# TensorE's order in a step of a fused recommender kernel: transposes, half products and layer-1 matmuls interleaved one by one

### What does this kernel compute?

```python
X = X_sparse + offsets                                # 1024 rows, 26 fields
E = emb_tables[:, X, :]
A = jnp.transpose(E, (1, 0, 2, 3))                    # 1024 x 26 x 26 x 16
dnn = A.reshape(A.shape[0], DNN_IN)                   # DNN_IN = 10816
dnn = dnn + jax.nn.relu(X_dense @ dense_W.T + dense_b)
h = jax.nn.relu(_bn(dnn @ W1.T + b1, g1, beta1))      # H1 = 256
h = jax.nn.relu(_bn(h @ W2.T + b2, g2, beta2))        # H2 = 128
out = h @ Wout.T + bout
return jax.nn.sigmoid(fm1 + fm2 + out)                # fm2: products of pairs of fields of A
```

### What was edited?

In a step, the twelve matmuls of TensorE are the same and compute the same. Their order before was T0 D0 T1 D1 T2 L0 T3 L1 L2 L3 L4 L5 (T a transpose, D a half product, L a layer-1 matmul); it is now T0 D0 L0 T1 D1 L1 T2 L2 T3 L3 L4 L5. The waits stay with T0, D0 and L0, and the signals with D1, T3 and L5.

```diff
                 u, v = j + D_AHEAD, j + T_AHEAD
                 turns = 0 <= v < NU
-                if turns:
-                    transpose(v, 0)
-                if u < NU:
-                    dense_product(u, 0)
-                if turns:
-                    transpose(v, 1)
-                if u < NU:
-                    dense_product(u, 1)
-                if turns:
-                    transpose(v, 2)
+                for i in range(HALF):
+                    if turns:
+                        transpose(v, i)
+                    if u < NU and i < 2:
+                        dense_product(u, i)
+                    if j >= 0:
+                        layer1(j, i, i + 1)
                 if j >= 0:
-                    layer1(j, 0, 1)
-                if turns:
-                    transpose(v, 3)
-                if j >= 0:
-                    layer1(j, 1, 6)
+                    layer1(j, HALF, 6)
```

### What did one profiled run look like?

How to read it: one execution, slowest core, us unless ns; L and a number is a source line. 1 busy time by engine, 2 the same in 40 slices (tenths; PEclk the granted TensorE clock), 3 DMA queues, 4 the chain that set the end, 5 groups by cost and what they waited for, 6 DMA issues and landing times.

```text
span 377.0 us, 6689 instructions
## 1 busy us (share of the span) xinstructions
PE 357.8 (95%) x2108; PEld 277.3 (74%) x2108; DVE 230.7 (61%) x864; ACT 270.8 (72%) x532; POOL 213.5 (57%) x242
## 2 busy tenths in 40 slices
PE   0598999999999999999999999999999999999996
PEld 0366777877777877777777778777787777787754
DVE  2746454554554555556556666676776777777573
ACT  2886989788888778786778777677766676666423
POOL 5777777777765736757476767377673754000000
PEclk9999999999999999999999999999999999999999
DMA  7877977767766637756565666376666678000000
GB/s 214 253 246 214 306 230 224 193 187 211 220 187 184 195 96 212 210 138 196 146 192 160 186 202 176 96 223 196 166 172 170 146 168 167 5 2 2 0 2 0
DMA packets 22553, 61.23 MB, mean 162 GB/s; under 512 B 4816, under 2 KB 5198, under 8 KB 22520
## 3 DMA queue, kind: packets, MB, share of 16 engines
q0 software_dynamic: 13312, 44.42, 43.0%
q1 hardware_dynamic: 8796, 15.33, 13.6%
q10 hardware_dynamic: 412, 1.07, 1.1%
HBM read 59.98 MB, written 0.83 MB: 161 GB/s over the span
## 4 chain that ended last, share of the span: by engine, by line
PE 88%; DVE 4%; ACT 3%; DMA 3%; issue 1%; ACTq 0%; DVEq 0%
PE acc L706 65%; PE xps L655 11%; PE xps L683 10%; DMA kept<-d 2%; PE xps L686 2%; DMA dense<-d 1%; DVE stats L594 1%; ACT dense L381 1%; ACT xhi L407 1%; DVE xlo L532 1%; ACT xps L398 1%; PE xps L764 1%; ACT kept L348 0%; ACT kept L350 0%; DVE stats L620 0%
## 5 line engine op out<-in xcount | busy, mean ns | idle before, releaser
L321 POOL DMA_INDIRECT gath<-table,idx x208 | 206.4, 992 | 69.8 <-issue 58.5
L532 DVE TENSOR_TENSOR xlo<-xps,xhi 128x512 fp32r<-128x512 f32 (+1 forms) x170 | 117.5, 691 | 130.9 <-ACT xhi L407 130.4
L398 ACT ACTIVATE xps<-xps 128x512 f32<-128x512 f32 (+1 forms) x170 | 99.4, 585 | 79.4 <-PE xps L655 78.9
L706 PE MATMUL acc<-xhi,whi 128*128 128x512 f32 (+1 forms) x340 | 144.2, 424 | 0.0
L706 PE MATMUL acc<-xlo,whi 128*128 128x512 f32 (+1 forms) x340 | 143.3, 421 | 0.0
L706 PE MATMUL acc<-xhi,wlo 128*128 128x512 f32 (+1 forms) x340 | 134.4, 395 | 0.0
L683 PE MATMUL xps<-identr,gathr 128*128 128x128 f32 x624 | 129.1, 265 | 1.3 <-ACT xps L398 1.3
L407 ACT CAST xhi<-xps 128x512 fp32r<-128x512 f32 (+1 forms) x170 | 100.9, 594 | 2.4 <-PE xps L686 2.3
L683 PEld LDWEIGHTS xps<-identr,gathr 128*128 128x128 f32 x624 | 89.2, 143 | 9.7 <-issue 1.6
L655 PE MATMUL xps<-xd,dense 126*128 126x256 bf16 (+1 forms) x340 | 81.8, 288 | 15.0 <-DVE xd L471 12.3
L706 PEld LDWEIGHTS acc<-xlo,whi 128*128 128x128 f32 (+1 forms) x340 | 64.1, 189 | 19.7 <-issue 0.2
(11 more groups left out here) (69 smaller groups left out, 112.2 us busy)
## 6 DMA issues: line engine op xcount, KB each, us to landing
wraw<-w1t SPq DMA_DIRECT2D x43, 256.0 KB, 3.7
gath<-table,idx POOLq DMA_INDIRECT x208, 3.9
dense<-parts SPq DMA_DIRECT2D x27, 84.0 KB
parts<-dense SPq DMA_DIRECT2D x1, 803.9 KB, 5.8
dense<-d ACTq DMA_DIRECT2D x1, 535.9 KB, 5.1
kept<-d ACTq DMA_DIRECT2D x1, 504.0 KB
kept<-x SPq DMA_DIRECT2D x1, 504.0 KB
dense<-parts SPq DMA_DIRECT2D x3, 47.9 KB
```

The lines of the kernel that those rows point to most:

```text
L321: nc.gpsimd.indirect_dma_start(gath[:, f % NA, t, :], None, table, bass.IndirectOffsetOnAxis(ap=idx[:, f, t:t + 1], axis=0)).then_inc(gath ...
L398: nc.scalar.activation(xps[u % NPS][0:w, :], xps[u % NPS][0:w, :], ACT.Relu).then_inc(relu_done, 1)
L532: nc.vector.tensor_tensor(xlo[0:w, u % NXT, :], xps[u % NPS][0:w, :], xhi[0:w, u % NXT, :].bitcast(f32), ALU.subtract).then_inc(lo_done, 1)
L706: ins = nc.tensor.matmul(acc[t][g][:], weights, moving, start=(kt == 0 and term == 0), stop=(kt == NKT - 1 and term == 2))
```

### How fast was the old version?

| what | before |
|---|---|
| median of 3 runs | 379.47 us (378.9 to 379.67) |
| profiled execution, its time | 378.81 us |
| its span in the profile | 377.0 us |
| TensorE matmuls (PE) busy | 357.8 us, 95% |
| TensorE weight loads (PEld) busy | 277.3 us, 74% |
| ScalarE busy | 270.8 us, 72% |
| VectorE busy | 230.7 us, 61% |
| GpSimd busy | 213.5 us, 57% |
| chain that ended last | PE 88% of the span, DVE 4%, ACT 3%, DMA 3% |
| granted TensorE clock | 0.999 of full speed |

### What was expected?

The prediction took TensorE to bound the kernel: 379.5 us before, plus 0 for an unchanged step, plus 0.3 for early waits, gives 379.8 us. The range was 377.9 to 383.2 us.

### Faster or slower?

Run time went up by 0.53%.

The changed kernel takes 381.27 us (median of 10 runs, 379.89 to 382.6) and the kernel before 379.02 us (median of 10, 378.22 to 381.31). The ratio is 1.0053 with a 95% interval of 1.0031 to 1.0076, so the change makes the kernel slower by 1.2 to 2.9 us.

A forecast was written before the change was run, and what follows sets the result against it.

The forecast's parts named there:

- TensorE bounds the kernel, so a step costs the sum of its matmuls: TensorE, busy 95% of the span, has no idle time from 60 to 350 us; a step sums its twelve matmuls.
- The step has the same pairs as before, so its sum doesn't change: Each step, old and new: two T-D at 0.18, two T-L at 0.35, four single L at 0.23, 1.98 us.
- The rival: 0.01 us more on two matmuls in each step, giving 383 us: Half products don't quite hide layer-1 weight loads: 3.4 us over 168 steps; chance of slower 0.38.
- a transpose might be cheaper behind a layer-1 matmul: Transposes cheaper there than behind a half product would make it faster; ends show at most 0.01 us; chance of faster 0.2.
- The handoffs get tighter but keep 0.7 us: T3 releases xhi 0.46 us later, L0 starts 0.30 earlier; a late xlo's 1.45 us margin falls to about 0.7.
- 0.3 us more of early waits: TensorE's waits for xlo, 3 times and 2.7 us in all, were expected to cost 0.3 us more.

### Why the range held the time, and which terms of the prediction missed

**The main cause.** The changed kernel is slower by 0.53% (interval 0.31 to 0.76%; 381.27 against 379.02 us). The traces show two reasons of nearly the same size. First, a steady step of twelve matmuls goes from 1987.1 to 1992.0 ns, which makes 0.65 us over the 143 steps between about 61 us and the last 8 steps (12 of them, which transpose a tile of tails, hardly change). The new neighbours are half products of 256 columns with a layer-1 matmul right behind: such a matmul costs 235 to 236 ns instead of 232, twice in a step, as the product doesn't quite hide its weight load, and the rest of the step gives back about 2.5 ns. With the new order everywhere but in the last 8 steps the kernel was slower by 0.19% (0.04 to 0.34%). Second, the last 8 steps lose 0.55 us: 0.37 us in one wait of TensorE for a copy on ScalarE, and 0.14 us in two steps with narrow half products. With the new order in the last 8 steps alone the kernel was slower by 0.14% (0 to 0.28%), and the trace has the 0.5 us in those steps.

**TensorE bounds the kernel, so a step costs the sum of its matmuls.** This held: PE has no idle time from 60 to 350 us in either trace, and what was lost in steady steps was lost inside TensorE.

**The step has the same pairs as before, so its sum doesn't change.** This is the step that failed. The pairs of transpose and layer-1 matmul did cost nearly the same (346.6 and 341.7 ns before, 344.4 and 341.9 after), but the sum priced a layer-1 matmul behind a half product as one behind another layer-1 matmul, a neighbour that the old order never had. The old rows invited this: behind a transpose, the pair takes 344 ns in the mean, which is 112 more than the 232 of a layer-1 matmul by itself, and a half product lasts 126. By that the load should have fitted with 14 ns to spare. The runs showed 361 to 362 ns for a half product and its layer-1 matmul, 129 more than 232, and the same 361 ns when the products had 128 columns instead of 256 and took 73 ns instead of 126. So the floor under the pair is higher behind the bf16 product than behind a transpose, by 17 ns, and it lies 3 to 4 ns above the half product's own length. That the pair's time doesn't depend on the product's length is the evidence for a hidden load that sets it; why the floor is higher was not tried. The ends of matmuls are modelled in the profile, so these few ns are less certain than the 4.9 of a whole step.

The Trainium skill, page "TensorE: Matmul & The Clock Gate", section "LDWEIGHTS (loading the stationary operand)", gives a weight load of P columns P / 1.2 ns, which by its figure is 107 ns for 128 columns. The measured floors of 112 and 129 ns are the ones to go by here, and the second lies clearly above that figure.

**The rival: 0.01 us more on two matmuls in each step, giving 383 us.** The mechanism was the right one, and its size was off: 3 to 4 ns on each, less what the rest of the step gives back, so 4.9 ns and not 20 in a step, and 0.65 us measured (about 0.74 with the 19 steps ahead of them at the same price, an estimate) and not 3.4. The prediction had seen that a transpose might be cheaper behind a layer-1 matmul and left it out of the sum; it is cheaper, but by no more than 1 to 2 ns.

**The handoffs get tighter but keep 0.7 us; 0.3 us more of early waits.** The unit whose `xlo` was ready 1.45 us ahead of its use kept 0.77 us, as forecast, and TensorE's waits for `xlo` stayed at 3 times and 2.7 us. That unit wasn't the tightest, though: behind the kernel's start another had 0.86 us (ready at 59.92, read at 60.78), and only 0.18 us of that was left (60.42 and 60.60). The 0.3 us was near the 0.37 us found, but that is luck: the wait is at another place, at the end, and on another buffer. The prediction followed T3 (the last transpose of a step, now later) to `xhi` to `xlo`, and not what else stands in ScalarE's queue behind `xhi`. There the copy of the last tails waits behind the rounding, and the first transpose of the very next step needs it, with a slack of only 0.33 us before the change (copy done at 356.00, last layer-1 matmul of the step done at 356.33). With nothing changed but T3 moved two layer-1 matmuls back, the same wait appeared and the kernel was slower by 0.23% (0.05 to 0.41%).

**Not in the prediction at all: the narrow tile.** A half product with 64 weight columns makes the next layer-1 matmul end 0.43 us behind it, where a transpose there paid 0.21 us instead of 0.06. Old order 2.51 us, new order 2.58, in two steps.

**The sum.** 0.74 + 0.55 = 1.3 us, where the prediction had 0.3; 0.74 holds the estimate for the 19 early steps, and the rest is measured in the traces. It stands inside the interval of the first measurement (1.2 to 2.9 us) and of the second (ratio 1.0045, 1.0028 to 1.0061, so 1.1 to 2.3 us). The medians of the two lie at 2.25 and 1.8 us. Whether the 0.5 to 0.95 us above the sum is scatter or a cost ahead of 61 us or behind the last layer-1 matmul stays open: in between, the parts account for the whole difference (0.65 + 0.55 against 1.20 us). The part ahead of 61 us is the one that differs most from profile to profile, by 2.7 us among seven, and it was late in a kernel with the old order there too.

**The range.** The forecast of 379.8 us lies 1.5 us under the measured 381.27. The range up to 383.2 held it because it reached as far as the rival, whose mechanism is about half of what happened, at a fifth of its size; the other half, the last steps, nobody had priced. The forecast also started from 379.5 us where ten runs gave 379.02, which made its distance from the measured time smaller by 0.5 us.

### What carries over to other kernels?

Price each matmul by its neighbour: where an order creates a pair that the trace doesn't have, its weight load may not be hidden, and the margin between "hidden" and "not" can be a few ns that count once in every step. Take such prices from the distances between ends in whole ns, averaged over many steps, and not from single rows: where every matmul of a kind lasts nearly the same, two decimals of a microsecond can be off by up to 5 ns in the same direction each time, and averaging doesn't remove that. A whole step's mean doesn't suffer from it, as the same kind stands at both ends. When a signal moves later, follow the queue of the engine that waits for it to the end of the loop: what is tight there is the instruction behind the one that was signalled, and the irregular last tiles have the least slack.

### What did the runs show of the hardware?

A transpose and a bf16 product don't hide a following fp32r weight load equally: over the 232 ns of the layer-1 matmul by itself, the pair took 112 ns more with a transpose ahead and 129 ns more with a product ahead, of 128 or of 256 columns. The 129 ns is from steps with fp32r transposes. In the 12 steps with transposes of tails, which take 110 ns each, a product and its layer-1 matmul took 346 ns, 114 more than 232, and 347 with 128 columns in place of 256: there too the length of the product made no difference, but the level is another. The load's own record doesn't show these differences, as it lasts 0.20 and 0.19 us. Here are three weight loads of the changed kernel in a middle step (PEld, the same columns as PE): the one of a layer-1 matmul behind a half product, the one of a transpose, and the one of a layer-1 matmul behind a transpose.

```profile
202.40 0.20 PEld L706 LDWEIGHTS acc<-xhi,whi 128*128 128x128 f32 x1
202.55 0.14 PEld L683 LDWEIGHTS xps<-identr,gathr 128*128 128x128 f32 x1
...
203.18 0.19 PEld L706 LDWEIGHTS acc<-xhi,wlo 128*128 128x128 f32 x1
```

Weight columns that go from 128 to 64 cost on both sides: the load of the narrow half product began only when the matmul ahead of it was nearly over (PEld idle for 0.24 us), and what stood behind it ended 0.15 to 0.19 us later than behind a full one:

```profile
350.29 0.11 PEld L655 LDWEIGHTS xps<-xd,dense 126*64 126x64 bf16 x1 [0.24 <-issue]
350.52 0.19 PEld L706 LDWEIGHTS acc<-xhi,whi 128*128 128x128 f32 x1
```

Of the same page of the Trainium skill, the section "Weight-path perf modes — Fast Weight Load (FWL) and DoubleRow" says that the faster load of weights that aren't fp32 wants exactly 128 of them. The narrow product agrees in so far as it ends 0.24 us behind its transpose instead of 0.126; which part of that is the load's own speed and which the missing overlap, no run here shows.
